# A loop plan moved by a tile: value matmuls, projections and copies of two attentions

### What does this kernel compute?

```python
x = x + attn_a(layernorm(layernorm(x)))      # causal, 16 heads of 64, no output projection
x = x + ffn(layernorm(x))                    # quantised, 1024 -> 4096 (gate, up) -> 1024
x = x + attn_b(layernorm(x))                 # not causal, then out @ w_proj.T + b_proj
x = x + ffn(layernorm(x))
# both attentions, per batch element (here one a core):
qkv = x @ w_qkv.T;  q, k, v = heads(qkv)     # 16 heads, head size 64
out = softmax(q @ k.T / 8 [causal mask in attn_a]) @ v
```

### What was edited?

Three places of the plan change. A group's first value matmul may come four tiles after the last of the group before, not three. In the second attention (not causal) the four pairs of projection matmuls of a block no longer stand in four tiles in a row (from 16k+5), but in four tiles that carry no row maxima (every second tile, from 16k+3 on), and the two copies stand two and three tiles after the last of them. In the first attention (causal) six of a pair's eight pairs of copies stand one tile later.

```diff
@@ value_due
             if v < len(kts) and kts[v] == 0:
                 norm[t + 1] = v
-                soonest = t + 3
+                soonest = t + 4
@@ p_due
     if not causal:
+        taken = [m * nb // 68 % nb for m in range(68)]
+        quiet = [i for i in range(nb) if (i + 100) % nb not in taken]
         for k in range(8):
-            for i in range(4):
-                mm[16 * k + 5 + i].append((k, 2 * i, 2))
+            its = [i for i in quiet if i >= 16 * k + 3]
+            for i, (ic, n) in zip(its, ((0, 2), (2, 2), (4, 2), (6, 2))):
+                mm[i].append((k, ic, n))
             for h in range(2):
-                ev[16 * k + 11 + h].append((k, h))
+                ev[i + 2 + h].append((k, h))
         return mm, ev
     for hl in range(2):
         w2, w3 = 40 * hl + 12, 40 * hl + 24
         for i in range(4):
             mm[w2 + 6 + i].append((4 * hl, 2 * i, 2))
         for h in range(2):
-            ev[w2 + 10 + h].append((4 * hl, h))
+            ev[w2 + 11 + h].append((4 * hl, h))
         for j in range(3):
             for i in range(2):
                 mm[w3 + 5 + 4 * j + i].append((4 * hl + 1 + j, 4 * i, 4))
             for h in range(2):
-                ev[w3 + ((7, 8), (11, 12), (15, 15))[j][h]].append((4 * hl + 1 + j, h))
+                ev[w3 + ((8, 9), (12, 13), (15, 15))[j][h]].append((4 * hl + 1 + j, h))
     return mm, ev
```

### Where does the old version spend its time?

One profiled execution on the slowest core, in us unless ns is written; L12 is line 12 of the kernel. 1 busy time (PEld: TensorE's weight loads), 2 busy tenths in 40 slices (PEclk: granted clock), 3 DMA queues, 4 the chain that ended last, 5 costly groups with the idle time before them and its releaser, 6 DMA issues.

```text
span 3413.5 us, 62467 instructions; the slowest of 8 cores (3388.1 to 3413.5 us)
## 1 busy us (share of the span) xinstructions
PE 2984.6 (87%) x18848; PEld 1419.3 (42%) x18848; DVE 2149.9 (63%) x3096; ACT 1750.3 (51%) x3134; POOL 340.8 (10%) x224
## 2 busy tenths in 40 slices
PE   4877888887899999997878988888997899999998
PEld 2333444444344444443324444444443444444443
DVE  3564566668578565651588777787774467675642
ACT  4677655555445343330426777777675344343421
POOL 0111366662000000000000000000000000000000
PEclk9988888887999999998998999999688999999999
DMA  7554466664645454648100000000212344464645
GB/s 205 179 178 150 125 200 190 186 207 155 216 161 167 167 191 143 221 143 247 31 7 2 8 8 8 8 2 2 57 37 95 142 151 165 142 220 141 202 150 189
DMA packets 127964, 443.38 MB, mean 130 GB/s; under 512 B 15264, under 2 KB 15520, under 8 KB 127264
## 3 DMA queue, kind: packets, MB, share of 16 engines
q1 hardware_dynamic: 109024, 366.50, 32.4%
q0 software_dynamic: 18624, 72.88, 7.8%
HBM read 395.16 MB, written 58.72 MB: 133 GB/s over the span
## 4 chain that ended last, share of the span: by engine, by line
PE 57%; DVE 14%; issue 11%; ACT 11%; DMA 5%; DVEq 1%; ACTq 0%; POOL 0%; SPq 0%; POOLq 0%
PE PA L591 10%; PE PA L533 7%; PE PB L824 6%; PE PB L783 6%; PE PA L824 6%; PE PA L613 6%; PE PA L783 5%; PE PB L557 5%; ACT E L1016 4%; DVE mx L1268 3%; ACT sil L1063 3%; PE PB L526 2%; DVE rm L1455 2%; DVE tgb L1484 2%; PE PB L650 2%
## 5 line engine op out<-in xcount | busy, mean ns | idle before, releaser
L1268 DVE TENSOR_REDUCE mx<-PB 128x2 f32<-128x1024 f32 (+3 forms) x787 | 899.8, 1159 | 357.6 <-PE PB L557 245.2
L1016 ACT ACTIVATE E<-PA 128x512 bf16<-128x512 f32 (+3 forms) x1664 | 883.0, 574 | 397.0 <-PE PA L613 198.0
L613 PE MATMUL PA<-Vp,E 128*128 128x65 bf16 x6272 | 455.0, 204 | 82.5 <-DVE OQ L1291 53.0
L613 PEld LDWEIGHTS PA<-Vp,E 128*128 128x128 bf16 x6272 | 386.6, 105 | 310.3 <-issue 187.3
L783 PE MATMUL PB<-xT,WGU 128*128 128x512 bf16 x2048 | 448.4, 380 | 11.3 <-DVE HP L1495 5.9
L591 PE MATMUL PA<-QA,KA 65*128 65x512 bf16 (+1 forms) x832 | 354.6, 448 | 72.4 <-ACT E L1016 58.9
L591 PE MATMUL PA<-QB,KB 128*128 128x512 bf16 (+1 forms) x832 | 300.6, 381 | 70.9 <-ACT E L1016 63.8
L557 PE MATMUL PB<-KA,QA 64*128 64x512 bf16 (+3 forms) x787 | 319.8, 406 | 22.3 <-DVE mx L1268 21.4
L533 PE MATMUL PA<-actT,WQK 128*128 128x512 bf16 x1024 | 317.8, 411 | 6.2 <-ACT QB L964 2.3
L557 PE MATMUL PB<-KB,QB 64*128 64x512 bf16 (+3 forms) x787 | 320.8, 408 | 0.0
L783 PEld LDWEIGHTS PB<-xT,WGU 128*128 128x128 bf16 x2048 | 199.2, 98 | 258.6 <-issue 26.7
(11 more groups left out here) (164 smaller groups left out, 3055.0 us busy)
## 6 DMA issues: line engine op xcount, KB each, us to landing
WGU<-wgu_t SPq DMA_DIRECT2D x254, 512.0 KB, 3.6
WD<-wd_t SPq DMA_DIRECT2D x128, 512.0 KB, 4.0
win<-wg POOLq DMA_DIRECT2D x35, 512.0 KB, 4.9
X<-x SPq DMA_DIRECT2D x8, 2048.0 KB, 11.5
win<-wu POOLq DMA_DIRECT2D x32, 512.0 KB, 4.6
win<-wd POOLq DMA_DIRECT2D x32, 512.0 KB, 4.4
wgu_t<-wtr SPq DMA_DIRECT2D x64, 256.0 KB, 2.7
win<-wu SPq DMA_DIRECT2D x32, 512.0 KB, 4.3
```

Source lines behind the costliest of these rows:

```text
L613: mm = pe.matmul(OV[:, j, 0:65], E[t % NE][:, j * 128:(j + 1) * 128], V4[:, kt, 2 * c + hl, 0:65], start=(kt == 0 and j == 0), stop=last, ...
L1016: act.activation(E[t % NE][:, c0:512], RB[bank_of["S", t]][:, c0:512], AF.Exp, scale=0.125).then_inc(S["exp"], 1)
L1268: dve.tensor_reduce(mx4[:, qt, :, ch], ps[:, :, 0:w], AXX, ALU.max).then_inc(S["aread"], 1)
```

### What were the times without the change?

| what | value |
|---|---|
| time, median of 3 runs | 3420.38 us (3412.86 to 3684.71) |
| profiled execution: its time | 3415.16 us |
| profiled execution: span of the slowest core | 3413.5 us |
| TensorE matmul busy | 2984.6 us (87%) |
| VectorE busy | 2149.9 us (63%) |
| ScalarE busy | 1750.3 us (51%) |
| chain that ended last: TensorE | 57% |
| chain that ended last: VectorE, ScalarE, issue | 14%, 11%, 11% |
| mean granted TensorE clock, this core | 0.925 |

### What was predicted before the run?

TensorE, fullest in the second attention (151.57 of 170 us), was taken as the bound, its idle time as winnable. 12 + 8 + 10 - 4 = 26 us off 3420 gave 3394 us, 8 times in 10 between 3355 and 3422 us.

### What happened to the run time?

Change in run time: -2.7%.

The kernel after takes 3327.51 us (median of 4 runs, 3324.18 to 3335.9), the kernel before 3417.02 us beside it: the ratio is 0.9732, with a 95% interval of 0.9695 to 0.9769. It is faster by 2.7%, 89.5 us, where 26 us were forecast. One of the four times before, 3684.71 us, is of a slower state that some executions of every kernel fall into; the ratios leave such times out, and without it the median before is 3413.66 us and the gain 86 us.

The account below looks back on a forecast made before the run.

Parts of the forecast that it names:

- Copies of the first attention: First attention: ScalarE's 46.1 us wait before copies is mostly hidden; of TensorE's 49 us of waits a fifth, 10 us, won.
- The later release of the bank: First attention: releasing the bank later costs some of the gain back, 4 us.
- The grace before a group's first value matmul: Second attention: the added grace covers most of the normalisation wait, 23 us, half of it on the path, 12 us.
- Projections in quiet tiles: Second attention: projections beside no row maxima shrink the heaviest tiles and VectorE's wait; 8 us, as the bank is held longer.
- The way to the other side: Second attention: longer bank hold starves ScalarE, late values catch up as maxima fall due; 34 us against 26, time 3428 us.

### Why the forecast had the direction and a third of the size

The kernel became 89.5 us faster (3417.0 to 3327.5 us). The cause is that waits inside two pipelined loops were taken away, and they were not hidden. With the copies of the first attention one tile later, and the first value matmul of a group where it was, the first loop was 37 us shorter; with the copies put back in the final kernel it was 25 us longer. In the second attention a later first value matmul brought 28 us alone and 22 us on top of the rest, and projections moved out of the tiles with row maxima 32 us alone. The loops, from 672.6 to 637.8 us and from 878.3 to 823.9 us, hold all of it. In the second a better granted clock came along, and by estimate a third to a half of its 54 us with it. The forecast was 26 us, with a range down to 3355 us, so the time lay outside it.

- **Copies of the first attention.** The forecast saw that ScalarE stood 1.4 us at each pair of copies and wrote: "Most of this is hidden", and "Of these 49 us I expect a fifth, 10 us", less 4 us for the bank that comes free later. This is the step that failed most: a net 6 us forecast against 37 us measured with the copies moved alone. It capped the gain by the waits of TensorE, 33.8 us for exponentials and 15.2 us for the normalisation. That cap is wrong for engines that wait on each other in a ring: ScalarE works in order, so an exponential whose score is long there stands behind the copy that isn't ready, TensorE's next score and value stand behind it, VectorE's row maximum behind those, and the delay shows in each list as something else. With the copies moved, ScalarE's wait at them fell from 65.4 to 17.0 us on core 5 while TensorE's wait for exponentials hardly moved (59.7 to 53.5 us in 200 to 820 us); the loop was shorter by 37 us. Most of that is not the clock: on core 0, with a mean clock of 0.82 both before and with the copies moved, the loop lost 29 us with TensorE as long busy (526.7 us both times). How the delay shows elsewhere is argued from the order of the lists; what a trace shows outright is the first link, below. The Trainium skill, in TensorE: Matmul & The Clock Gate, Architectural detail, calls the ScalarE and VectorE queues strict first in, first out; the trace agrees, with an exponential that starts 1.57 us after its score is done. From the first attention before, core 1, in order of time (start us, duration us, [idle before, releaser]), the score, the projection matmuls, the copy and the exponential of that score:

```profile
541.72 0.38 PE L591 MATMUL PA<-QB,KB 128*128 128x512 bf16 x1
...
542.06 1.03 PE L533 MATMUL PA<-actT,WQK 128*128 128x512 bf16 x4
...
543.18 0.59 ACT L964 ACTIVATE KA<-PA 64x512 bf16<-64x512 f32 x1 [2.32 <-PE PA L533]
...
543.67 0.58 ACT L1016 ACTIVATE E<-PA 128x512 bf16<-128x512 f32 x1
```

The score is there at 542.10 us, ScalarE is idle, and yet the exponential starts at 543.67 us, behind the copy, whose projection ends at 543.09 us.

- **The later release of the bank.** The forecast took 4 us off for it. Putting the copies back made the kernel slower by 23 us, so whatever it costs is small beside the wait; the cost itself was not measured apart.
- **The grace before a group's first value matmul.** "of which I expect half on the path, 12 us", said the forecast for the second attention. The mechanism was right, and the term was less than half of what came: with this change alone 22 us of wait went on core 5 (30.3 to 8.4 us) and the loop lost 28 us. What failed is not surely the half. The loop's mean clock rose from 0.93 to 0.95 in that run, a gain for which the forecast had no term; by the estimate under the clock below, about 12 of the 28 us go with it, and 16 are left of 22 us of wait. With a fifth tile of grace the wait was 2.0 us and the loop 1.8 us shorter, within the spread between cores (821.1 to 832.0 us). For the first attention the forecast named no part of its own; there the grace brought 12 us alone, no more than the spread between cores, and nothing beside the moved copies.
- **Projections in quiet tiles.** "I give this 8 us, because the score bank is now held 11 tiles of 16". With the projections moved and the first value matmul where it was, the second loop was 32 us shorter, part of it with the clock, so this term was too small as well. A tile with both kinds of work took 1.20 us from score to score, one with either 0.77 us, and ScalarE, at 0.60 us a tile, stood idle 0.6 to 0.7 us behind each heavy one. With the projections spread as widely but set beside row maxima, 32 such tiles in a pair, the loop took 855.8 us in place of 823.9 us: what pays is that heavy work doesn't meet. That kernel holds the bank as long as the final one, has twice as many meeting tiles as the kernel with the old places and the later value matmul, and is 5 us slower than it. So the longer hold, which kept the forecast's term small, cost at most 5 us net of what the spread itself brings; the two were not told apart.
- **The way to the other side**, ScalarE starved by the longer hold and by catching up two values a tile, did not happen as a loss: the second loop became 54 us shorter, and its parts add up nearly whole (28 and 32 us). A trace of it may be in the first attention of a kernel whose projection matmuls stood one tile earlier instead of the copies later: more projections fell into catching-up tiles there, and it kept only 14 of the 25 us that the later copies bring there.
- **The clock.** The forecast left it out. Over the whole second loop the mean granted clock on core 5 rose from 0.93 to 0.98: less of the time was spent at the lower of the two levels (1.2 GHz). From the loop's first exponential to its last, before and after:

```profile
core 5: us, PE busy (x) PEld busy (x) DVE busy (x) ACT busy (x) POOL busy (x), PEclk, DMA share, GB/s
1775.00:2653.00 878.00, 768.44 (x6754) 395.88 (x6753) 654.70 (x724) 629.71 (x1154) 2.64 (x5) 0.93 0.08 24
1745.00:2567.00 822.00, 733.33 (x6761) 377.60 (x6761) 651.38 (x724) 632.86 (x1154) 2.64 (x5) 0.98 0.09 26
```

Of the 56 us that this core won, TensorE was 35 us less busy with the same matmuls and 21 us less idle. Windows of the exponentials (line 1016) on core 5 before, with their number, clock, DMA share and GB/s:

```profile
core 5: us, ACT busy (x), PEclk, DMA share, GB/s
1900.00:2000.00 100.00, 67.09 (x123) 0.95 0.04 7
2100.00:2200.00 100.00, 66.98 (x122) 0.95 0.03 7
2300.00:2400.00 100.00, 68.68 (x126) 1.00 0.01 2
```

and the first two of them (line 1019) after:

```profile
1900.00:2000.00 100.00, 72.60 (x132) 1.00 0.04 7
2100.00:2200.00 100.00, 72.38 (x131) 1.00 0.04 7
```

At clock 1.00 both, 126 tiles became 132 in 100 us; from 0.95 to 1.00 before, 122 or 123 became 126. From 122.5 to 131.5 tiles is 9; 3 to 4 of them go with the clock and 5 to 6 with the waits, so by estimate a third or somewhat more of the second loop's gain came with the clock. The cores of one kernel give another estimate: before, the loop took 891.5 us on a core with 0.91 and 878 us on those with 0.93; after, 830 us with 0.96 and 824 us with 0.97. At some 6 us for 0.01, the rise of the median core from 0.93 to 0.97 goes with 24 of the 54 us, and the rise to 0.95 with the later value matmul alone with 12 of its 28 us. That the smaller gaps of TensorE caused the better clock was not tried apart. The Trainium skill, in TensorE: Matmul & The Clock Gate, What's actually happening, says that the throttled state is the default and activity releases it; by that rule a loop with fewer gaps would be granted more, and these rows agree in direction. Not every row does: with a fifth tile of grace TensorE waited less and had 0.83 on core 5 from 2300 to 2400 us, where the kernel with four tiles had 1.00 (TensorE's wait for the normalisation on core 5 was 1.5 us in 1800 to 2400 us, against 4.9 us).

### What carries over to other kernels?

Where engines work their lists in order and feed each other in a ring, do not write a wait off as hidden because its engine is idle elsewhere, and do not cap it by the waits that another engine shows: 48 us less at ScalarE's copies was 37 us less of loop (29 us on a core with the clock unchanged), and 22 us less at TensorE's value matmul was 28 us less, part of it with a better clock. Lay out optional work so that no two kinds meet in one tile, and judge a layout by its longest tile (1.20 against 0.77 us), not by its mean. Where a consumer waits for its producer, try one tile more between them; for the value matmuls one tile took most of the wait away, and a second changed the loop by 1.8 us, within the spread between cores. When two kernels are compared, look at the granted clock of the stretch before a gain is put down to waits alone.

### What was not expected of the hardware?

The granted clock rose in the second attention's loop, with the same matmuls and TensorE already 89% busy, once its waits were shorter: on core 5 from 1900 to 2300 us 0.95 in each 100 us window before and 1.00 in each after. In the first attention's loop it stayed low, 0.82 before and 0.83 after on core 5 (193 to 830 us), though ScalarE's wait at the copies fell from 65.4 to 18.2 us there. Why the clock moved in one loop and hardly in the other, no run shows.
